# Q/k weights ahead of later batches, channels sorted for whole spills, row products between the projections

### What is the reference?

```python
mod = (_silu(L0_c) @ L0_wmod).reshape(L0_c.shape[0], 6, 1, -1)
sa, ca, ga, sb, cb, gb = (mod[:, 0], mod[:, 1], mod[:, 2], mod[:, 3], mod[:, 4], mod[:, 5])
ga = (2 * (ga >= 0) - 1) * jnp.maximum(jnp.abs(ga), 0.25)
gb = (2 * (gb >= 0) - 1) * jnp.maximum(jnp.abs(gb), 0.25)
h = _layernorm(x, axis=-1) * (1 + ca) + sa
x = x + ga * _L0_attn_ref(h, Wq, bq, Wk, bk, Wv, bv, Wo, bo)
h = _layernorm(x, axis=-1) * (1 + cb) + sb
x = x + gb * _L0_ffn_ref(h, w_router, wg, wu, wd, sg, su, sd)

# _L0_attn_ref
q = (x @ Wq.T + bq).reshape(B, N, H, D).transpose(0, 2, 1, 3)
k = (x @ Wk.T + bk).reshape(B, N, H, D).transpose(0, 2, 1, 3)
v = (x @ Wv.T + bv).reshape(B, N, H, D).transpose(0, 2, 1, 3)
scores = jnp.einsum('bhqd,bhkd->bhqk', q, k) * SCALE
scores = jnp.where(mask[None, None], NEG_INF, scores)
attn = jax.nn.softmax(scores, axis=-1)
out = jnp.einsum('bhqk,bhkd->bhqd', attn, v)
return out.transpose(0, 2, 1, 3).reshape(B, N, C) @ Wo.T + bo
```

### What was edited?

q and k: the channels of the q/k weights are sorted so that partition (d, pair of heads) holds both heads of a pair in two column blocks. High and low parts are then written whole, each to two places of one DRAM tensor per q and k (four transfers of 256 KB for q and for k; before four of 128 KB for q and six for k), the high parts as soon as they exist, and a half's strips come back in one transfer of 512 KB (before in four of 128 KB). The biases are loaded in the sorted order by eight small transfers on ScalarE's queue. The q/k weights are loaded second, behind x of batch 0, and split first for q, then for k; statistics and norm of batches 2 and 3 go behind the projections of batch 0. `rows_by_batch` goes between the q and the k projection of batch 1, in banks 0 and 1.

```diff
-        def spill(queue, qk, b, m):
-
-            queue.wait_ge(s_clo, 4 * b + 2 * qk + m + 1)
-            dram = (q_dram, k_dram)[qk][b, m]
-            for at, part in enumerate((c_hi[qk], c_lo[qk], c_hi[qk])[0:2 + qk]):
-                queue.dma_start(dram[:, at, :, :], part[:, m, :].bitcast(fp32)).then_inc(s_spill[qk][2 * b + m], 16)
+        PLACES = (((0, 2), (1, 3)), ((0, 3), (1, 2)))
+
+        def spill(queue, qk, b, part):
+
+
+            if part == 0:
+                queue.wait_ge(s_chi, 2 * b + qk + 1)
+            else:
+                queue.wait_ge(s_clo, 4 * b + 2 * qk + 2)
+            for place in PLACES[qk][part]:
+                queue.dma_start(strips_dram[qk][b, :, place, :, :, :].rearrange("i d a n -> (d a) i n"),
+                                (c_hi, c_lo)[part][qk][:, :, :].bitcast(fp32)).then_inc(s_spill[qk][b], 16)
 
         def strips(queue, qk, b, m):
-
             half = 2 * b + m
-            queue.wait_ge(s_spill[qk][half], 16 * (2 + qk))
+            queue.wait_ge(s_spill[qk][b], 16 * 4)
             if half >= HR:
                 queue.wait_ge(s_s, QP * (half - HR + 1))
-            rows_of = (q_dram, k_dram)[qk][b, m].rearrange("(a i) u d n -> i (u d) a n", i=2)
-            for i in range(2):
-                for part in range(2):
-                    at = slice(2 * STR * i + STR * part, 2 * STR * i + STR * part + STR)
-                    first = D * part * qk
-                    queue.dma_start(st[qk][at, half % HR, :, :], rows_of[i, first:first + STR]).then_inc(s_strip[half], 16)
+            queue.dma_start(st[qk][:, half % HR, :, :],
+                            strips_dram[qk][b].rearrange("i u d a n -> (i u d) a n")[:, QP * m:QP * m + QP, :]).then_inc(s_strip[half], 16)
...
             load_x(0)
+            sp.dma_start(wqk_raw[:, :, :], wqk).then_inc(s_wqkl, 16)
             load_x(1)
+            sp.dma_start(wv_raw[:, :, :], wv).then_inc(s_wvl, 16)
             load_x(2)
             load_x(3)
-            sp.dma_start(wqk_raw[:, :, :], wqk).then_inc(s_wqkl, 16)
-            for half in range(2):
-                sp.dma_start(bqk_all[half * GH * D:(half + 1) * GH * D, :],
-                             bqk.rearrange("(r u d) t g -> u r d (t g)", r=GH, u=2)[0]).then_inc(s_small, 16)
-            sp.dma_start(wv_raw[:, :, :], wv).then_inc(s_wvl, 16)
...
-            for m in range(2):
-                spill(sp, 0, 0, m)
...
+            for part in range(2):
+                spill(sp, 0, 0, part)
+            spill(sp, 1, 0, 1)
             for m in range(2):
                 strips(sp, 0, 0, m)
             for b in range(1, B):
                 for qk in range(2):
-                    for m in range(2):
-                        spill(sp, qk, b, m)
+                    for part in range(2):
+                        spill(sp, qk, b, part)
...
-        def weights_of(qk, k):
+        def weights_of(qk, k, i):
 
             o = (qk * KC + k) * P
-            return wqk_raw[:, :, o:o + P].rearrange("p g (r u d) -> p g r u d", u=2, d=D)[:, :, :, 0, :]
-
-        def parts_of(tile, qk, k):
-            return tile[:, qk, k, :].rearrange("p (g r d) -> p g r d", g=G, d=D)
+            rows_of = wqk_raw[:, :, o:o + P].rearrange("p g (h i u d) -> p i u d g h", h=2, i=2, u=2)
+            return rows_of[:, i, 0, :, :, :]
+
+        def parts_of(tile, qk, k, i):
+            return tile[:, qk, k, i * P:(i + 1) * P].rearrange("p (d g h) -> p d g h", d=D, g=G)
...
-            for b in range(2):
-                ln_transpose(pe, b)
+            ln_transpose(pe, 0)
 
             def rows_by_batch():
 
                 pe.wait_ge(s_wmod[1], 16)
+                pe.wait_ge(s_mod, 2)
...
+            pe.wait_ge(s_wqks, 1)
+            project(0, 0)
+            ln_transpose(pe, 1)
             pe.wait_ge(s_wqks, 2)
-            project(0, 0)
             project(1, 0)
             pe.wait_ge(s_wvs, 2)
             value_products(0)
             project(0, 1)
+            rows_by_batch()
             project(1, 1)
             pe.wait_ge(s_maskr, 2)
             for U in range(3):
+                if U == 0:
+                    pe.wait_ge(s_gstep, 3)
                 if U == 1:
                     pe.wait_ge(s_clo, 4 * 2)
                     pe.wait_ge(s_v, 1)
                 scores(U)
-                if U == 1:
-                    rows_by_batch()
...
+            for qk in range(2):
+                for i in range(2):
+                    for h in range(2):
+                        act.dma_start(bqk_sb[h::2, qk, i:i + 1],
+                                      bqk.rearrange("(h i u d) t g -> h i u t d g", h=2, i=2, u=2)[h, i, 0, 2 * qk]).then_inc(s_bias, 16)
+
+            def weights_high(qk):
+                for k in range(KC):
+                    for i in range(2):
+                        act.activation(parts_of(wc_full, qk, k, i), weights_of(qk, k, i), ACT.Copy, scale=(1.0, SCALE)[qk]).then_inc(s_wqkf, 1)
+                act.wait_ge(s_wqkf, (qk + 1) * KC * 2)
+                act.activation(wc_hi[:, qk, :, :], wc_full[:, qk, :, :], ACT.Copy).then_inc(s_wqkh, 1)
+
             act.wait_ge(s_wqkl, 16)
-            for qk in range(2):
-                for k in range(KC):
-                    act.activation(parts_of(wc_full, qk, k), weights_of(qk, k), ACT.Copy, scale=(1.0, SCALE)[qk]).then_inc(s_wqkf, 1)
-                act.wait_ge(s_wqkf, (qk + 1) * KC)
-                act.activation(wc_hi[:, qk, :, :], wc_full[:, qk, :, :], ACT.Copy).then_inc(s_wqkh, 1)
+            weights_high(0)
             ln_high(act, 0)
+            weights_high(1)
...
-            act.wait_ge(s_small, 16 * 5)
-            act.wait_ge(s_bk, 4)
-            for qk in range(2):
-                heads_high(qk, 0)
-            for m in range(2):
-                spill(act, 1, 0, m)
-            strips(act, 1, 0, 0)
-            for qk in range(2):
-                heads_high(qk, 1)
-            strips(act, 1, 0, 1)
+            act.wait_ge(s_bias, 16 * 8)
+            heads_high(0, 0)
+            ln_high(act, 1)
+            act.wait_ge(s_bk, 1)
+            heads_high(1, 0)
+            spill(act, 1, 0, 0)
...
+            strips(act, 1, 0, 0)
+            heads_high(0, 1)
+            strips(act, 1, 0, 1)
+            heads_high(1, 1)
...
+            dve.wait_ge(s_xload[0], 16)
+            ln_stats(dve, 0)
+            ln_norm(dve, 0)
+            modulation()
+            ln_full(dve, 0)
+            weights_low(0)
+            ln_low(dve, 0)
+            dve.wait_ge(s_xload[1], 16)
+            ln_stats(dve, 1)
+            weights_low(1)
+            ln_norm(dve, 1)
...
+            dve.wait_ge(s_bk, 1)
+            heads_low(0, 0)
+            ln_full(dve, 1)
+            ln_low(dve, 1)
+            heads_low(1, 0)
+            for b in range(2, B):
+                dve.wait_ge(s_xload[b], 16)
+                ln_stats(dve, b)
+            for b in range(2, B):
+                ln_norm(dve, b)
             dve.wait_ge(s_const, 4)
+            dve.wait_ge(s_small, 16 * 3)
             values_out(0)
-            for qk in range(2):
-                heads_low(qk, 1)
+            heads_low(0, 1)
+            rows_out()
+            heads_low(1, 1)
+            gates()
```

More of the change, by code:

```diff
@@ L45 @@
 EXP_MAX = 87.0
-SPARE = 728
+SPARE = 740
 GAP = 1110
@@ L158, in adaln_block_kernel @@
         bqk_sb = sb("bqk_sb", [P, 2, 2], where=a1)
-        bqk_all = sb("bqk_all", [P, 3 * G], where=a1)
         splits_to = nc.sbuf_bytes_remaining
@@ L262, in adaln_block_kernel @@
         s_wqkf = sem("s_wqkf")
+        s_bias = sem("s_bias")
         s_bk = sem("s_bk")
@@ L266, in adaln_block_kernel @@
         s_clo = sem("s_clo")
-        s_spill = [[sem(f"s_spill{n}{j}") for j in range(HALVES)] for n in "qk"]
+        s_spill = [[sem(f"s_spill{n}{b}") for b in range(B)] for n in "qk"]
         s_strip = [sem(f"s_strip{j}") for j in range(HALVES)]
@@ L349, in adaln_block_kernel @@
         h_keep = x_sb
-        q_dram = nc.dram_tensor("q_dram", (B, 2, STRIP, 2, D, N), fp32).ap()
-        k_dram = nc.dram_tensor("k_dram", (B, 2, STRIP, 3, D, N), fp32).ap()
+        strips_dram = [nc.dram_tensor(f"{n}_dram", (B, 2, STR // D * 2, D, NP, N), fp32).ap() for n in "qk"]
         rows_dram = nc.dram_tensor("rows_dram", (B, 4, C), fp32).ap()
@@ L412, in _ @@
             slots_by_pair = slots_x[0:PAIRS * SW, :].rearrange("(r t p) c -> p r t c", p=P, t=TB)
-            part = PAIRS // G
+            per = PAIRS // G
             def zero_slots(b):
                 for t in range(TB):
-                    sp.dma_start(slots_by_pair[:, b * part:(b + 1) * part, t, :],
-                                 zeros[:, t:t + 1, :].to_broadcast([P, part, XW])).then_inc(s_zero, 16)
-            for m in range(2):
-                spill(sp, 0, 0, m)
+                    sp.dma_start(slots_by_pair[:, b * per:(b + 1) * per, t, :],
+                                 zeros[:, t:t + 1, :].to_broadcast([P, per, XW])).then_inc(s_zero, 16)
```

(80 more changed lines are left out.)

### What did one profiled run look like?

The page is one execution under the profiler, slowest core; times in us unless marked ns, Lnnn a source line. Parts: engine busy times, 40 slices in busy tenths (PEclk is TensorE's granted clock), DMA queues, the critical chain, the costliest instruction groups (busy, mean ns, idle before and its releaser), DMA issues.

```text
span 415.9 us, 8156 instructions
## 1 busy us (share of the span) xinstructions
PE 364.6 (88%) x2744; PEld 318.7 (77%) x2744; DVE 286.1 (69%) x643; ACT 227.4 (55%) x520; POOL 110.5 (27%) x124
## 2 busy tenths in 40 slices
PE   2654899999989699999899989999999999999940
PEld 2652477686867588888688789999999999999940
DVE  4723686879798854256962486888888888888820
ACT  1505376857779523464222556767676767676610
POOL 5303023400000100000076341434343434343433
PEclk9995899999999899999989999999999999999995
DMA  7457587754940099975072418232322233232262
GB/s 270 172 172 235 175 294 261 211 140 135 272 143 2 0 359 334 418 275 233 0 259 85 84 47 119 47 68 49 64 48 65 49 65 49 64 48 65 33 146 25
DMA packets 36353, 58.03 MB, mean 140 GB/s; under 512 B 6516, under 2 KB 32372, under 8 KB 34904
## 3 DMA queue, kind: packets, MB, share of 16 engines
q1 hardware_dynamic: 27112, 44.02, 31.3%
q0 software_dynamic: 6832, 11.33, 14.3%
q10 hardware_dynamic: 2384, 2.36, 1.9%
HBM read 41.87 MB, written 16.87 MB: 141 GB/s over the span
## 4 chain that ended last, share of the span: by engine, by line
PE 56%; DVE 17%; DMA 7%; ACT 6%; POOL 6%; issue 5%; ACTq 1%; POOLq 0%; DVEq 0%
PE ps L674 43%; POOL slots_x L582 4%; PE ps L842 3%; DVE nmax L1316 2%; PE ps L824 2%; PE ps L829 2%; PE ps L858 2%; ACT w_hi L1228 2%; DVE w_lo L1612 2%; DMA wmod_first<-in_wmod 2%; POOL acc L600 2%; DMA slots_x<-x_all,slot_i 2%; DVE p_t L1323 1%; DMA st_k<-k_dram 1%; PE ps L970 1%
## 5 line engine op out<-in xcount | busy, mean ns | idle before, releaser
L1612 DVE TENSOR_TENSOR w_lo<-w_raw,w_hi 128x768 fp32r<-128x768 f32 x72 | 68.9, 957 | 10.8 <-ACT w_hi L1228 7.6
L600 POOL DMA_INDIRECT acc<-y_out,of_slot x23 | 36.7, 1595 | 93.6 <-DVE y_out L1625 91.1
L1228 ACT ACTIVATE w_hi<-w_raw 128x768 fp32r x72 | 60.3, 837 | 0.0
L1226 ACT ACTIVATE r_f<-ps 128x256 f32<-128x256 f32 (+1 forms) x75 | 25.0, 334 | 47.2 <-PE ps L674 44.7
L674 PE MATMUL ps<-xt_hi,w_hi 128*128 128x256 f32 x160 | 47.6, 297 | 0.7
L674 PE MATMUL ps<-xt_hi,w_lo 128*128 128x256 f32 x160 | 45.3, 283 | 0.0
L674 PE MATMUL ps<-xt_lo,w_hi 128*128 128x256 f32 x160 | 45.2, 283 | 0.0
L1097 ACT ACTIVATE p_sb<-ps,nmax 128x256 f32<-128x256 f32 (+1 forms) x128 | 43.5, 440 | 0.4 <-DVE nmax L1316 0.4
L674 PE MATMUL ps<-xt_lo_odd,w_hi 128*128 128x128 f32 x140 | 38.6, 275 | 0.0
L674 PE MATMUL ps<-xt_hi_odd,w_lo 128*128 128x128 f32 x140 | 38.5, 275 | 0.0
L1316 DVE TENSOR_REDUCE nmax<-ps 128x2 f32<-128x256 f32 x64 | 32.5, 548 | 8.3 <-PE ps L829 8.0
(11 more groups left out here) (248 smaller groups left out, 1009.2 us busy)
## 6 DMA issues: line engine op xcount, KB each, us to landing
w_raw<-in_experts SPq DMA_DIRECT2D x8, 1920.0 KB, 12.4
st_q<-q_dram SPq DMA_DIRECT2D x32, 128.0 KB, 3.2
w_raw<-in_shared SPq DMA_DIRECT2D x2, 1920.0 KB, 9.8
st_k<-k_dram SPq DMA_DIRECT2D x24, 128.0 KB, 3.2
slots_x<-zeros SPq DMA_DIRECT2D x8, 260.0 KB, 4.5
xg<-slots_x SPq DMA_DIRECT2D x8, 256.0 KB, 3.0
k_dram<-c_hik SPq DMA_DIRECT2D x12, 128.0 KB
x_all<-in_x SPq DMA_DIRECT2D x4, 256.0 KB, 4.6
```

The costliest lines, as they stand in the source:

```text
L600: pool.indirect_dma_start(acc[:, :], bass.IndirectOffsetOnAxis(ap=of_slot[:, block, AT_TOKEN - C:AT_TOKEN - C + 1].bitcast(i32), axis=0), ...
L1226: act.activation(r_f[:, ring, 0:WIDE[odd]], ps[:, i, 0:WIDE[odd]], ACT.Silu).then_inc(s_rsilu, 1)
L1228: act.activation(w_hi[:, tile, :], next_weights(2, eid, tile), ACT.Copy).then_inc(s_wh, 1)
L1612: dve.tensor_tensor(w_lo[:, tile, :], next_weights(2, eid, tile), w_hi[:, tile, :].bitcast(fp32), ALU.subtract).then_inc(s_wlo, 1)
```

### How fast was the old version?

| | |
|---|---|
| time, median of 3 runs | 417.37 us (415.19 to 419.41) |
| the profiled execution's own time | 417.6 us |
| its span | 415.9 us |
| TensorE matmuls busy | 364.6 us (88%) |
| VectorE busy | 286.1 us (69%) |
| ScalarE busy | 227.4 us (55%) |
| HBM read / written | 41.87 MB / 16.87 MB |

### What was expected?

TensorE waiting for the first strips was taken to set the end; 1.5 us (first projection), 3 us (spill and strips) and 4.87 us (row products) make 9.4 us, less half a microsecond: 408.5 us, range 404 to 415 us.

### Did it help?

Faster: a run takes 1.2% less time than it did.

The changed kernel takes 412.43 us (median; 411.59 to 413.39) where the kernel before takes 417.37 us: a ratio of 0.988, 95% interval 0.9854 to 0.9906. That is 4.9 us less, a little over half of the 8.9 us forecast.

The account below looks back on a forecast made before the run.

Parts of the forecast that it names:

- their 4.87 us leave the path: Row products at attention's start: moved into the time in which the strips travel, they were to save their full 4.87 us.
- The first projection starts 1.5 us earlier: Before attention: q/k weights second in the queue, each half of the split awaited alone, start the first projection 1.5 us earlier.
- From k's low part to the strips 12.8 us become about 10: k's spill and strips before the first scores: earlier high parts and fewer transfers were to save 3 us.
- These bytes hold back the strips of all four batches: Strips of every batch: 2 MB of spill, not 1.25, delays each by 3 us, about 421 us; slower by over 1% 0.09.
- the rival: Strongest way to a slower kernel: more spill bytes delay each batch's strips by 3 us, about 421 us; chance 0.09.
- the 9.4 us that were added up: Start of attention: sum of the gains from the earlier first projection, quicker spill and strips, and moved row products.
- the half microsecond kept back: Between the projections: half a microsecond deducted from the gain for what TensorE and VectorE now do there.

### Why the forecast had the direction right and the gain almost twice too large

**The main cause.** The kernel is faster because the first scores begin sooner: with weights, spills and strips as changed and the row products left in their old place, the time was 413.42 us beside 417.07 us, 3.65 us less (3.2 us by the ratio of the means). In that kernel's trace k's low parts end when they ended before (24.15 and 24.11 us), and the strips land 9.2 us behind them and not 12.8 us: the gain comes from spill and strips, not from the earlier weights. What in them does it (fewer transfers, their layout, or the high parts leaving earlier) was not taken apart. The move of the row products adds less: 1.0 to 1.5 us when it was made alone (416.11 us beside 417.61 us; the interval reaches down to nothing), and 1.0 us by the medians, 1.8 us by the ratios, when it was made last (412.43 against 413.42 us). The two parts together come to the measured 4.9 us within these uncertainties.

**The step that failed: "their 4.87 us leave the path".** They did leave it: between the scores of attention's unit 0 and unit 2 (a unit is two heads, counted from 0) the changed kernel is 4.27 us quicker. What the forecast left out is that they were also what brought TensorE's clock back. Before, the granted clock reached 1.00 near 43 us, while they ran (40.4 to 45.3 us); with them put back into the changed kernel it again reached 1.00 while they ran, near 39 us. Without them TensorE waits for strips until 35.4 us and then works with gaps, at 0.50 until some 49 us, which is 1.2 GHz, the lower level; from unit 2's scores to unit 5's the kernel takes 12.08 us and not 10.04. With the row products moved alone it is the same 12.08 us. With meaningless products filling those waits the clock stayed at 1.00, the same units took 9.12 us, and the kernel took 409.5 us, 2.9 us less. The Trainium skill ("TensorE: Matmul & The Clock Gate", section "HAM oscillation — how this bites in real kernels") tells of a matmul kernel in which TensorE waits on transfers between short bursts of matmuls and starts each burst at the low clock. This trace has one such wait, from 30.7 to 35.4 us, and agrees but for the first half microsecond behind it: the first score product still ran at the full clock, and from 36 to some 49 us the clock was at 0.50.

**"The first projection starts 1.5 us earlier": over-sized, and it was not what mattered.** The forecast counted only the q/k weights, but the first projection also waits for h, and h for the modulation weights. It started 0.77 us earlier (16.05 us, not 16.82), since the modulation weights landed 1.05 us later (8.77 us, not 7.72) with the q/k weights now second in the queue; that this queueing is the reason was not isolated. Other executions show how far such starts wander: 15.6 to 16.3 us in six traces with the new order of loads, 16.1 and 16.8 us in two with the old. What the strips wait for is k, and k's projection was put behind batch 1's norm and transposes: k's low parts ended 0.37 us later than before (23.9 to 24.5 us in the five traces with this order, 23.1 and 24.1 us in the two with the old), so no sooner. With k's projection first they ended 1.83 us sooner than in the changed kernel.

**"From k's low part to the strips 12.8 us become about 10": right in kind.** It took 10.74 us (24.48 to 35.22 us), 2.1 us less, not 3; with the row products in their old place 9.2 us. One part of what is missing is that the second halves' strips are now asked for together with the first: with them, and batch 1's spills, held back, the strips took 3.8 us and not 5.64.

**What the forecast did not see at all.** With the row products went what follows them on VectorE: the copies out of PSUM (the evictions) and the gates computed from them (2.1 us). They now stand ahead of the first maxima, with which the softmax of unit 0 begins. In the changed kernel VectorE is done with them at 35.90 us, 0.9 us before the first maxima begin (36.78 us), which wait for the scores, so they cost nothing there. But they bound what earlier strips can give: with the second halves' strips held back the first scores began 2.4 us sooner and the time fell by 0.5 us only, which is within the spread of the executions; it fell by 2.05 us more (to 409.9 us) once the gates stood behind the maxima again.

**"These bytes hold back the strips of all four batches": not so.** HBM writes rose by 3.15 MB, and from unit 5 on, still in batch 0, the changed kernel takes what the kernel before took (362.1 and 362.3 us), where the rival had 3 us more for each later batch. The greater bytes are felt in batch 0 at most.

In sum, of the 9.4 us that were added up, 3.94 us were there when unit 5's scores began in the trace (51.33 us, not 55.27): 2.8 us are missing at the first scores (1.9 at k's projection, 0.9 in the transfers), 0.6 us in the row products, and 2.0 us went to the clock. But for the half microsecond kept back, every term was counted too high; that 412.43 us still lies inside 404 to 415 us is owed to the width of that range.

### What carries over to other kernels?

Work taken out of a stretch in which TensorE waits in short gaps is worth its time less what it did for the clock: look at the granted clock behind it before you count it in full. When work moves, list everything that moves along (evictions and their followers on other engines) and see what it now stands ahead of; here a second path, VectorE's, lay 0.9 us behind the first and capped the gain when the strips came sooner. And when the last of several transfers sets the start, look at what that transfer waits for: k's projection first brought the first scores 1.5 us sooner here, though no gain in time could be told.

### What did the runs show of the hardware that had not been expected?

- With the row products between the projections, k's way to the strips is longer: 10.7 us against 9.2 us in the changed kernel with and without the move, 14.0 against 12.8 us in the kernel before. The two kernels of a pair ask for the same data transfers before the strips land. In four kernels (the changed one, TensorE kept busy, and the two with the second halves held back) k's strips could be issued only 5.1 us behind k's low parts, and a code load of 0.02 MB on the instruction queue falls between 26 and 28 us; where none falls there, with the row products put back and with k's projection first, it was 4.0 and 4.4 us. This is a coincidence in the traces, and its cause was not isolated.
- The granted clock of the changed kernel reads 1.00 between 16 and 22 us, but there products of 256 columns start 0.21 us apart, and from 22.2 us on 0.12 us. So a 1.00 ahead of the first fall shown in a trace does not prove the full clock; the spacing of equal matmuls does.
